# Adding the residual and its sums on VectorE behind the attention loops of a graph network kernel

## The edit

VectorE adds what TensorE turned, read from PSUM, to the residual in `y_t`, in place, and sums it in the same instruction. TensorE only turns. ScalarE has no part in this stage, and the semaphore `means_kept` goes.

```diff
 # ScalarE
-                def keep_means(step, u, turn):
-                    take(act, xT_made)
-                    for f in range(kout[l]):
-                        made, col = T_ps[u][:, f * PAIR * P:(f + 1) * PAIR * P], bass.ds(step, 1)
-                        if isinstance(step, int):
-                            ...
-                        else:
-                            last = s.activation(y_t[:, f, bass.ds(step * (PAIR * P), PAIR * P)], made, ACT.Copy, accum_out=bn_parts[:, f, col])
-                    last.then_inc(means_kept, 1)
-
-                in_steps(act, keep_means)
 # TensorE, turn_means
-                            t.matmul(to, x_st[u][:, (b * kout[l] + f) * P:(b * kout[l] + f + 1) * P], ident[:, :], start=True, stop=False)
-                            last = t.matmul(to, ident[:, :], y_t[:, f, bass.ds((step * PAIR + b) * P, P)], start=False, stop=True)
+                            last = t.transpose(to, x_st[u][:, (b * kout[l] + f) * P:(b * kout[l] + f + 1) * P], ident[:, :])
 # VectorE
-                def means_done(step, u):
-                    take(dve, means_kept)
-
-                in_turn(stage_means, means_done)
+                def add_res(f, low, high, made, part=None):
+                    at = y_t[:, f, low:high] if isinstance(low, int) else y_t[:, f, bass.ds(low, PAIR * P)]
+                    return link.mark(v.scalar_tensor_tensor(at, made, 1.0, at, ALU.mult, ALU.add, accum_out=part))
+
+                def keep_means(step, u):
+                    take(dve, xT_made)
+                    for f in range(kout[l]):
+                        made, part = T_ps[u][:, f * PAIR * P:(f + 1) * PAIR * P], bn_parts[:, f, bass.ds(step, 1)]
+                        if isinstance(step, int):
+                            real = N - step * PAIR * P
+                            add_res(f, N, NP, made[:, real:])
+                            kept = add_res(f, N - real, N, made[:, 0:real], part)
+                        else:
+                            kept = add_res(f, step * (PAIR * P), None, made, part)
+                    link.wait(kept)
+
+                in_turn(stage_means, keep_means)
```

More of the change, by code:

```diff
@@ L331, in program @@
         shrink_reset = sem("shrink_reset")
-        means_kept, bn_in, bn_done, silu_in, silu_done = (sem(n) for n in ("means_kept", "bn_in", "bn_done", "silu_in", "silu_done"))
+        bn_in, bn_done, silu_in, silu_done = (sem(n) for n in ("bn_in", "bn_done", "silu_in", "silu_done"))
         row_ready = sem("row_ready")
@@ L789, in _ @@
                                      ex_in[:, 0:SLOTS, :], ACT.Exp).then_inc(exp_done, 1)
-                def keep_means(step, u, turn):
-                    take(act, xT_made)
-                    for f in range(kout[l]):
-                        made, col = T_ps[u][:, f * PAIR * P:(f + 1) * PAIR * P], bass.ds(step, 1)
-                        if isinstance(step, int):
-                            real = N - step * PAIR * P
-                            s.activation(y_t[:, f, N:NP], made[:, real:], ACT.Copy)
-                            last = s.activation(y_t[:, f, N - real:N], made[:, 0:real], ACT.Copy, accum_out=bn_parts[:, f, col])
-                        else:
-                            last = s.activation(y_t[:, f, bass.ds(step * (PAIR * P), PAIR * P)], made, ACT.Copy, accum_out=bn_parts[:, f, col])
-                    last.then_inc(means_kept, 1)
-                in_steps(act, keep_means)
                 junk_t = [af[:, f * N:(f + 1) * N] for f in range(kout[l])]
```

## The program it belongs to

```python
for gw, a_s, a_d, gb, aw, ab, g, b in layers:
    res = x @ aw + ab
    x = _gat(x, src, dst, gw, a_s, a_d, gb, n) + res    # out = segment_sum(alpha * xw[src]) + bias
    x = jax.nn.silu(_bn_train(x, g, b))                 # mean and variance over the nodes
```

## Where the time went without the edit

| what | value |
|---|---|
| median of 3 executions | 4908.68 us |
| the profiled execution's own time | 4919.42 us |
| its span in the trace | 4917.9 us |
| GpSimd busy | 2781.4 us (57% of the span) |
| TensorE products busy | 2780.7 us (57%) |
| VectorE busy | 2375.0 us (48%) |
| ScalarE busy | 595.5 us (12%) |
| mean granted TensorE clock | 0.709 of full speed |

### Profiler output for the unedited kernel

One profiled execution on the slowest core, in us unless ns is written; L12 is line 12 of the kernel. 1 busy time (PEld: TensorE's weight loads), 2 busy tenths in 40 slices (PEclk: granted clock), 3 DMA queues, 4 the chain that ended last, 5 costly groups with the idle time before them and its releaser, 6 DMA issues. The chain is left out here.

```text
span 4917.9 us, 62825 instructions
## 1 busy us (share of the span) xinstructions
PE 2780.7 (57%) x13804; PEld 1994.1 (41%) x13804; DVE 2375.0 (48%) x7342; ACT 595.5 (12%) x1968; POOL 2781.4 (57%) x2942
## 2 busy tenths in 40 slices
PE   0666679962665655556666555565654444444444
PEld 0555456541343433344444433343443333333333
DVE  5766644134455555555345555555533333333332
ACT  2111113001200000000220000000021000000001
POOL 2000002023777777777277777777727777777773
PEclk9777689986777777877787777777775555555555
DMA  3122226540444444444244444444423222222222
GB/s 68 62 88 89 89 103 261 185 153 21 102 109 109 109 109 109 108 109 109 40 103 109 108 109 109 108 109 109 108 38 55 56 57 56 57 56 57 56 56 21
DMA packets 246378, 451.12 MB, mean 92 GB/s; under 512 B 163276, under 2 KB 165074, under 8 KB 241469
## 3 DMA queue, kind: packets, MB, share of 16 engines
q0 software_dynamic: 122928, 318.15, 27.6%
q1 hardware_dynamic: 111150, 128.71, 7.8%
q10 hardware_dynamic: 12144, 2.18, 0.2%
HBM read 392.00 MB, written 57.21 MB: 91 GB/s over the span
## 5 line engine op out<-in xcount | busy, mean ns | idle before, releaser
L494 POOL DMA_INDIRECT rows_all<-gat_tab,ell x2664 | 2516.9, 945 | 820.8 <-issue 624.8
L998 PE MATMUL banks<-rows_all,ident 128*128 128x264 f32 (+1 forms) x5328 | 1801.2, 507 | 1559.0 <-PEq L118 1559.0
L998 PEld LDWEIGHTS banks<-rows_all,ident 128*128 128x128 f32 x5328 | 1303.0, 285 | 2056.4 <-issue 1869.3
L1570 DVE COPY lrel<-m_all 128x8 f32 x666 | 147.9, 222 | 1527.5 <-DMA rows_all<-gat_tab,ell 1198.8
L1595 DVE TENSOR_TENSOR rows_all<-rows_all,banks 128x1024 f32<-128x1024 f32 (+1 forms) x666 | 685.0, 1042 | 136.4 <-DVE ex_in L1583 136.4
L787 ACT ACTIVATE banks<-ex_in 128x40 f32<-128x40 f32 x666 | 138.3, 208 | 3076.4 <-ACTq L118 3076.4
L494 POOL DMA_INDIRECT edges<-sw_d,edge_pick x28 | 34.6, 1235 | 510.6 <-POOLq L118 498.5
L857 PE MATMUL banks<-rows_all 128*128 128x52 bf16 x4992 | 191.6, 204 | 213.9 <-PEq L118 207.9
L1548 DVE TENSOR_TENSOR acc<-acc,banks 128x264 f32 (+1 forms) x675 | 259.3, 384 | 43.8 <-DVEq L118 11.7
L857 PEld LDWEIGHTS banks<-rows_all 128*128 128x128 bf16 x4992 | 181.1, 109 | 232.9 <-issue 232.6
L1541 DVE TENSOR_TENSOR acc<-acc,banks 128x264 f32 (+1 forms) x675 | 259.7, 385 | 5.2 <-DVE acc L1548 4.6
(11 more groups left out here) (276 smaller groups left out, 2223.7 us busy)
## 6 DMA issues: line engine op xcount, KB each, us to landing
rows_all<-gat_tab,ell POOLq DMA_INDIRECT x2664
x_t<-adj_d SPq DMA_DIRECT2D x11, 3328.0 KB, 11.0
y_t<-adj_d SPq DMA_DIRECT2D x11, 3328.0 KB, 10.8
adj_d<-x_t SPq DMA_DIRECT2D x7, 3328.0 KB, 9.8
adj_d<-y_t SPq DMA_DIRECT2D x6, 3328.0 KB, 11.1
ell<-ell_d SPq DMA_DIRECT2D x666, 2.5 KB
acc<-key_d SPq DMA_DIRECT2D x1, 1664.0 KB, 6.3
acc<-vec_d SPq DMA_DIRECT2D x1, 1664.0 KB, 21.0
```

The lines of the kernel that those rows point to most:

```text
L494: return g.indirect_dma_start(out=dst, out_offset=None, in_=table, in_offset=bass.IndirectOffsetOnAxis(ap=idx, axis=0))
L998: last = t.matmul(sum_ps[u % SUMS][:, 0:width], ident[:, :], rows[u][:, r * width:(r + 1) * width], start=(r == 0), stop=(r == SLOTS - 1))
L1570: v.tensor_copy(lrel[:, SLOTS, :], plane(m_all[:, now, :]))
```

## A guess before measuring

The prediction took a ring between engines to bound the stage, VectorE alone after the change. Turns costing 3.3 us against 3.0 gained in last steps and first turns came to nothing: 4909 us, range 4898 to 4919.

## Measured

The kernel needs nearly the same time, 0.16% less.

| | before | after |
|---|---|---|
| median, 21 executions of each | 4907.25 us | 4899.87 us |
| lowest to highest | 4903.77 to 4912.48 | 4896.98 to 4906.14 |
| ratio | 1 | 0.9984, 95% interval 0.9977 to 0.9991 |
| span of the profiled execution | 4917.9 us | 4897.0 us |
| first scaling to the sum of the sums, layers 0, 1, 2 | 33.80, 33.12, 22.18 us | 29.96, 29.98, 21.92 us |

The kernel became 7.4 us faster. The three changed stages explain 7.24 us of it. The profiled spans lie 20.9 us apart, but what differs beyond the stages (11.1 us ahead of the first of them, 1.3 us between the first and the second and 1.3 between the second and the third) is of code that did not change, and the medians do not show it.

The account below looks back on a forecast made before the run.

Parts of the forecast that it names:

- The place and the ring: Behind the three attention loops, some 90 us touchable; VectorE, TensorE and ScalarE wait on each other, 4.74 us for two wide steps.
- VectorE alone sets the pace: In the changed stage, TensorE's shortened turn hides behind VectorE's adds, so VectorE's scaling, adds and gaps set each turn's time.
- The pace: Two wide steps on VectorE after the change: 2 x 0.69 scaling, 4 x 0.50 adds and gaps, 4.92 us against 4.74.
- The gaps: VectorE's idle times in a turn: 0.28 us from one body to the next, 0.70 over the loop's edge, 1.54 together.
- The narrow pace: Two narrow steps on VectorE after the change: 2 x 0.42 + 2 x 0.50 + 1.54, 3.38 us against 3.2.
- A price of 3.3 us for all turns: Six turns per layer, slower on VectorE, were to cost about 1.1 us each layer, 3.3 in all.
- The last step of each stage: Loses half of TensorE's products and the hop to ScalarE, gaining about 0.5 us per layer.
- the gain of the first turn of each loop: First turn, 7.6 us before, was to gain an estimated 0.5 us per layer, as ScalarE has no loop body to begin.
- the change halves TensorE's products: In the changed stage, TensorE was to have half its products, its shortened turn hidden behind VectorE's adds.
- the two ways to miss: Slower, 4929 us, through dearer adds; faster, 4897 us, through shorter VectorE gaps; over 0.2% slower or faster had 0.13 each.
- The adding form with its sum: Strongest way to end slower: 0.3 us more than the plain add, over 65 adds some 20 us, time 4929; slower 0.13.
- VectorE's gaps: Way to end faster: VectorE's gaps half as long as taken, time 4897 us; faster by over 0.2% had 0.13.

## Afterwards

### Why the prediction was wrong: the first turn of each loop was TensorE's, most of it at 1.2 GHz

The change acts in one stage behind each of the three attention loops. The forecast was no change (4909 us against 4908.68); measured was 4899.87 against 4907.25, a gain of 7.4 us or 0.16%, clear of no change (95% interval of the ratio 0.9977 to 0.9991). It still lies inside the range of 4898 to 4919 us, but not by the forecast's terms.

The main cause: in the kernel before, TensorE had 16 entries in each wide step (two products for each of four blocks, two entries a product), and at the start of each loop it ran them at the lower level of its clock, 3.4 us a step in layer 0 (granted clock 0.51; in layer 2 it was 0.50, in layer 1 0.50 for 3.4 us of the first turn). The change leaves 4, a transpose being one entry, 0.85 us at the same clock. The first part of the stage fell from 8.89, 8.21 and 5.86 us to 5.95, 5.96 and 4.47, 6.6 us of the 7.24 that the three stages gained. Three kernels that differ in TensorE's part alone show it: VectorE's adds with both products kept (the residual counted twice) took 89.3 us for the three stages (before 89.1), with one product for each block 85.5, and with transposes, the changed kernel, 81.9. Their first parts were 8.09, 8.09 and 5.78 us, then 6.8, 6.4 and 4.8, then 5.95, 5.96 and 4.47. Their times against the kernel before were 1.0005, 0.9994 and 0.9984; the intervals of neighbours overlap, those of the first and the last do not.

Point by point:

- The place and the ring (VectorE scales, TensorE turns, ScalarE copies, and VectorE waits for it before it scales again: 4.74 us for two steps of a wide layer) were right, and so was that VectorE alone sets the pace of the later turns after the change: 4.64 us a wide turn in every kernel with its adds, whether TensorE had 4, 8 or 16 entries a step.
- The pace was put at 4.92 us wide and measured 4.64. The two adds of a step overlap, the second starts 0.35 us after the first and hides the reading of its sum: 0.77 us in place of 1.00. The gaps were larger than taken, 0.39 + 0.26 + 0.38 + 0.66 = 1.69 against 1.54. So 2 x 0.69 + 2 x 0.77 + 1.69 = 4.61, the 4.64 but for rounding. The narrow pace was put at 3.38 and measured 3.41, by luck: its adds were priced too high and its gaps too low by about the same. A price of 3.3 us for all turns became nothing: over four turns a layer 0.41 and 0.40 us were gained and 0.81 lost.
- The last step of each stage was put at 0.5 us gained per layer. The sixth turn and the last step together gained 0.49 and 0.49 us in the wide layers, 0.1 of it the turn's, and lost 0.32 in the narrow one, 0.2 of it the turn's: about 0.4, 0.4 and -0.1 for the step itself.
- The step that failed is the gain of the first turn of each loop, "an estimate of 0.5 us per layer", laid to ScalarE, which would no longer have a loop body to begin. It gained 2.94, 2.25 and 1.39 us, and it was TensorE's. The timeline before told it: two entries of TensorE spanned 0.64 us at the start of the loop and 0.39 later, and ScalarE's first copy started 0.23 us behind the first step's products, as its next one did. A mean granted clock of 0.90 over the whole stage (2400 to 2434) hid a first turn at half speed.
- That the change halves TensorE's products was too small as well: half of the instructions are left, but a quarter of the entries.
- The clock itself is a part of the cause. With two unread products ahead of the turns of the kernel before the clock rose 3.5 us earlier in layer 0 and the first part took 7.22 us in place of 8.89; in layer 1 it rose 0.6 us earlier, with the same 3.4 us of the turns at the lower level, and nothing changed. With seven unread products, which took 5.16 us, the clock rose 2.1 us after the first scaling in place of 5.8 in layer 0, but the turns waited for them and the first part took 9.03 us: the delay ate the gain. That is one profiled execution each. How the 6.6 us of the first parts split between the lower clock and the number of entries is not shown.
- ScalarE's hop did not have to go for a gain. With transposes and ScalarE's copies, the residual left out, a wide turn took 3.82 us and the kernel 0.9956 of the time before, against 0.9984 with VectorE's adds: of the 21.8 us that TensorE's shorter work gave there, 14.6 are missing in the changed kernel, where VectorE has the adds that the other kernel leaves out.
- Of the two ways to miss that were named, neither came. The adding form with its sum cost no 0.3 us more than a plain add (0.42 us for 128x256, against 0.43 for a plain one of 128x264 in the kernel before). VectorE's gaps were not half as long; had they been, 18 turns x 0.77 = 13.9 us would have made 4895 us, not the 4897 that was written.

### What to carry to other kernels

Read the first turn of a short loop by itself: where an engine's clock is low at its start, the steady pace of the later turns says nothing of it, and with six turns a first one of 7.6 in place of 4.7 us is almost a tenth of the stage. Count the entries of a product against those of a transpose in the rows before pricing them, and price neighbouring instructions by their start-to-start distance, not by the sum of their durations. Work that is moved off a ring has to be costed on the engine that takes it: here the adds gave back two thirds (14.6 of 21.8 us) of what the lighter TensorE step had freed.

### What the runs showed of the hardware

- A transpose of 128x128 in fp32 is one entry and a product by the identity two. At the lower clock entries start 0.213 us apart for both, so a block costs 0.21 against 0.43 us. The later turns of layer 0 with the product in place of the transpose had a mean granted clock of 0.74, with the transpose 0.50. The Trainium skill, in "TensorE: Matmul & The Clock Gate", Part 4: PE-mode transpose, says that the clock's upper level does not come in for transposes. The trace agrees as far as it goes: with transposes the clock rose in none of the three stages. But in layer 2 it did not rise with the single product either (0.50, TensorE busy for 11.93 of 17.80 us), and in the wide layers TensorE was also busy for less of the time with transposes (10.87 of 24.00 us against 15.89 of 24.80). So no run here shows that it is the transpose that keeps the clock low.
- A VectorE instruction that reads PSUM and SBUF, adds and sums (128x256, fp32) takes 0.42 us, and neighbours start 0.35 us apart, the reading of the sum (0.08 us) between them. ScalarE's copy of the same size with its sum takes 0.38 and 0.20 us.
- In all three kernels with VectorE's adds the last loop of the program, which did not change, took 21.1 us on VectorE where it took 19.7 in the others, with an idle time over the edge from one turn to the next of mostly 1.02 in place of 0.80 us. GpSimd's stores, which run beside it, ended no later after its start (35.3 us). What makes the edge longer stays open.
